# A fused four-stage conditional network in float32: tile 1's adapter product moved in front of its expert product, and fc1's second half turned by VectorE instead of TensorE

## The diff under test

The adapter product l1a of tile 1 and its h1 and h1_sum steps go from round 1 to round 2, still ahead of l0. fc1's second half is no longer transposed by TensorE in round 2: GpSimd loads it in 32x32 blocks at the plan's "diag" stage, with eight DMAs, and VectorE transposes it in place; the high part and the remainder are then taken from SBUF, ahead of l1a in the plan. Of the lora steps of batch entry 0, the VectorE transpose goes from round 4 to 5, lora_a_lo from 7 to 6, lora_b from 5 to 6, lora_b_lo from 7 to 8. The filling products at the start multiply zeros, set first by GpSimd, in place of the identity, and there are seven instead of six.

```diff
-WARM_UP = 6
+WARM_UP = 7
...
+    put(2, "fc1_turn", fc1_1)
+    for name in ("w_hi", "w_lo"):
+        put(2, name, fc1_1)
+    for at, piece in ((0, fc2_0), (1, fc2_1)):
-    for at, piece in ((0, fc2_0), (1, fc2_1), (2, fc1_1)):
...
-    for batch, at in ((0, (4, 4, 7, 5, 7)), (1, (27, 27, 28, 29, 30))):
+    for batch, at in ((0, (5, 4, 6, 6, 8)), (1, (27, 27, 28, 29, 30))):
         for n, name in enumerate(("lora_t", "lora_a", "lora_a_lo", "lora_b", "lora_b_lo")):
             put(at[n], name, batch)
-    for at, name in ((1, "l1a"), (1, "h1"), (1, "h1_sum"), (2, "h1_hi"), (2, "h1_lo"), (2, "l0"), (2, "x1_copy"), (3, "l1b"), (3, "s"), (3, "stats"),
+    for at, name in ((2, "l1a"), (2, "h1"), (2, "h1_sum"), (2, "h1_hi"), (2, "h1_lo"), (2, "l0"), (2, "x1_copy"), (3, "l1b"), (3, "s"), (3, "stats"),
                      (4, "centre"), (4, "x2_tok"), (6, "ln_out"), (6, "x2_hi"), (7, "x2_lo"), (7, "x2")):
         put(at, name, 1)
...
+FC1_LATE = (0, "fc1_1")
...
+                if SLOT[PIECES[n]] == SLOT[FC1_LATE]:
+                    sp.wait_ge(plain_lo, BY_DVE.index(FC1_LATE) + 1)
...
-            load_piece(PIECE_NO[(0, "fc1_1")])
...
-                mm(bank[:, 0:P], ident[:], ident[:], start=True, stop=True)
-            pe.wait_ge(ident_ready, 1)
+                mm(bank[:, 0:P], out_tok[:, 0, 0:P], out_tok[:, 0, 0:P], start=True, stop=True)
+            pe.wait_ge(filler_ready, 1)
             for n in range(WARM_UP):
                 keep_busy(acc[:, 0])
+            pe.wait_ge(ident_ready, 1)
...
+                    if arg == FC1_LATE:
+                        act.wait_ge(fc1_turned, 1)
+                        source = raw[:, SLOT[arg]]
...
+                elif name == "fc1_turn":
+                    dve.wait_ge(fc1_loaded, 16 * K * QUARTERS)
+                    v.transpose(raw[:, SLOT[arg]], raw[:, SLOT[arg]]).then_inc(fc1_turned, 1)
...
-                    source = pair(("w_plain", arg))
+                    source = raw[:, SLOT[arg]] if arg == FC1_LATE else pair(("w_plain", arg))
...
+            g.memset(out_tok[:, 0, 0:P], 0.0).then_inc(filler_ready, 1)
...
+                if name == "diag":
+                    rows = fc1_w[HALF:F, :].rearrange("(b r) (k a c) -> k a r b c", r=BLOCK, k=K, c=BLOCK)
+                    parts = raw[:, SLOT[FC1_LATE]].rearrange("p (k b c) -> p k b c", k=K, c=BLOCK)
+                    for k in range(K):
+                        for a in range(QUARTERS):
+                            pool.dma_start(parts[a * BLOCK:(a + 1) * BLOCK, k], rows[k, a]).then_inc(fc1_loaded, 16)
```

## The computation

```python
x = x + (einsum('bnh,boh->bno', x, W0[i]) + b0[i])                       # layer 0: expert linear, 256x256
h = relu(einsum('bsh,bha->bsa', x, W1[j]) + b1[j])                       # layer 1: adapter 256 -> 64 -> 256, layer norm
x = x + layernorm(x + einsum('bsa,bah->bsh', h, W2[j]) + b2[j]) * gamma[j] + beta[j]
h = gelu(einsum('bnd,hd->bnh', x, fc1_w) + fc1_b)                        # layer 2: 256 -> 1024 -> 192 shared + 64 expert
x = x + concat([h @ fc2_w.T + fc2_b, h @ We[k].T + be[k]])
h = relu(x @ wi.T + 2 * lora_common(x) + 2 * lora_expert[i](x))          # layer 3: 256 -> 1024 -> 256 with rank 16 + 16
x = x + (h @ wo.T + 2 * lora_common(h) + 2 * lora_expert[i](h))
```

## The kernel as it stood

| what | before |
|---|---|
| median of three runs (lowest, highest) | 233.78 us (233.56, 233.96) |
| profiled execution, its own time / its span | 233.51 us / 231.8 us |
| TensorE (PE) busy | 224.9 us, 97% |
| VectorE (DVE) busy | 142.3 us, 61% |
| ScalarE (ACT) busy | 110.3 us, 48% |
| GpSimd (POOL) busy | 33.7 us, 15% |
| chain that ended last | PE 77%, DVE 10%, DMA 4%, issue 3%, ACT 2% |
| granted TensorE clock | full in all 40 slices |

### One profiled run, no edit

The page is one execution under the profiler, slowest core; times in us unless marked ns, Lnnn a source line. Parts: engine busy times, 40 slices in busy tenths (PEclk is TensorE's granted clock), DMA queues, the critical chain, the costliest instruction groups (busy, mean ns, idle before and its releaser), DMA issues.

```text
span 231.8 us, 3358 instructions
## 1 busy us (share of the span) xinstructions
PE 224.9 (97%) x1124; PEld 187.3 (81%) x1124; DVE 142.3 (61%) x236; ACT 110.3 (48%) x180; POOL 33.7 (15%) x34
## 2 busy tenths in 40 slices
PE   7999999989999999999999999999999999999993
PEld 6988798867888888688898888888888888889993
DVE  1676767997758939985679846363734493226222
ACT  2636874866647563237674623264466352222220
POOL 2920002202004440500000100000043421000000
PEclk9999999999999999999999999999999999999999
DMA  4499574446457111551050013100320002304102
GB/s 142 121 350 119 73 106 108 69 69 101 66 87 123 28 16 17 81 77 14 3 84 8 0 29 49 17 0 0 48 45 0 0 0 42 45 7 66 27 0 90
DMA packets 73303, 13.49 MB, mean 58 GB/s; under 512 B 68910, under 2 KB 72838, under 8 KB 73286
## 3 DMA queue, kind: packets, MB, share of 16 engines
q1 hardware_dynamic: 72534, 12.74, 31.0%
q10 hardware_dynamic: 528, 0.52, 0.6%
q0 software_dynamic: 224, 0.01, 0.1%
HBM read 10.11 MB, written 2.10 MB: 53 GB/s over the span
## 4 chain that ended last, share of the span: by engine, by line
PE 77%; DVE 10%; DMA 4%; issue 3%; ACT 2%; POOL 1%; POOLq 1%; DVEq 0%; SPq 0%
PE hid_ps L742 12%; PE hid_ps L744 11%; PE hid_ps L743 11%; PE acc L742 10%; PE acc L743 10%; PE acc L744 9%; DMA bias_raw<-in_L_cond_experts_b_dram 3%; PE acc L963 1%; PE acc L962 1%; DVE stats L1266 1%; PE acc L961 1%; DVE hid_lo L1165 1%; DMA idx<-in_itok_B_dram 1%; PE pairs L747 1%; PE pairs L857 1%
## 5 line engine op out<-in xcount | busy, mean ns | idle before, releaser
L1151 ACT ACTIVATE hid_hi<-hid_ps 128x512 fp32r<-128x512 f32 x32 | 19.1, 597 | 56.6 <-PE hid_ps L744 56.6
L1344 DVE SCALAR_TENSOR_TENSOR hid_lo<-hid_ps,hid_hi 128x512 fp32r<-128x512 f32 x32 | 21.9, 684 | 31.7 <-ACT hid_hi L1151 31.7
L1146 ACT ACTIVATE hid_hi<-hid_ps,bias 128x512 fp32r<-128x512 f32 x32 | 22.0, 688 | 36.1 <-PE hid_ps L744 36.0
L1165 DVE TENSOR_TENSOR hid_lo<-hid,hid_hi 128x512 fp32r<-128x512 f32 x32 | 22.0, 691 | 12.9 <-ACT hid L1149 12.8
L742 PE MATMUL hid_ps<-res_hi,fc_hi 128*128 128x512 f32 x64 | 25.7, 401 | 1.0 <-DVE res_lo L1304 1.0
L742 PE MATMUL hid_ps<-res_hi,wi_hi 128*128 128x512 f32 x64 | 25.6, 400 | 0.2
L742 PE MATMUL acc<-hid_hi,fc_hi 128*128 128x512 f32 x64 | 25.7, 401 | 0.0
L744 PE MATMUL hid_ps<-res_hi,fc_lo 128*128 128x512 f32 x64 | 25.4, 396 | 0.0
L743 PE MATMUL acc<-hid_lo,fc_hi 128*128 128x512 f32 x64 | 25.4, 396 | 0.0
L744 PE MATMUL hid_ps<-res_hi,wi_lo 128*128 128x512 f32 x64 | 25.3, 396 | 0.0
L743 PE MATMUL hid_ps<-res_lo,fc_hi 128*128 128x512 f32 x64 | 25.3, 396 | 0.0
(11 more groups left out here) (193 smaller groups left out, 439.6 us busy)
## 6 DMA issues: line engine op xcount, KB each, us to landing
raw<-in_L_cond_fc_w_dram SPq DMA_DIRECT2D x3, 512.0 KB, 7.1
out_dram<-out_tok SPq DMA_DIRECT2D x24, 64.0 KB, 2.0
raw<-in_L_cond_wi_dram SPq DMA_DIRECT2D x16, 64.0 KB, 2.3
raw<-in_L_cond_wo_dram SPq DMA_DIRECT2D x32, 32.0 KB, 2.0
x_tok<-in_x_dram SPq DMA_DIRECT2D x16, 64.0 KB, 2.4
x_tok<-x_tok SPq DMA_DIRECT2D x32, 32.0 KB, 2.0
x_tok<-in_x_dram ACTq DMA_DIRECT2D x1, 512.0 KB, 3.5
raw<-in_L_cond_weight_dram SPq DMA_DIRECT2D x2, 256.0 KB, 3.7
```

What stands on the lines that cost most here:

```text
L1146: fn(dst, hid_ps[:, arg % 2], ACT.Gelu, bias=bias_fc1(j)).then_inc(hid_hi_s, 1)
L1151: fn(dst, hid_ps[:, arg % 2], ACT.Relu).then_inc(hid_hi_s, 1)
L1165: return v.tensor_tensor(lo, whole, hi.bitcast(F32), ALU.subtract)
L1344: v.scalar_tensor_tensor(out=hid_lo[:, s], in0=hid_ps[:, arg % 2], scalar=0.0, in1=hid_hi[:, s].bitcast(F32), op0=ALU.max, op1=ALU.subtrac ...
```

## A guess before measuring

TensorE was taken to bound the kernel, with VectorE's queue setting its wait before round 8. 1.03 us off, 1.0 of new wait and 1.0 of old wait off gave near 1.0 us gained: 232.8 us, range 231.8 to 234.2.

## Timing with the edit

About level: a run takes 0.33% less time than it did.

The changed kernel took 232.97 us (median of 20 runs, 232.25 to 233.62) against 233.68 us (20 runs, 233.31 to 234.12) before: a ratio of 0.9967, 95% interval 0.9959 to 0.9976. That is 0.33% faster, 0.7 to 0.8 us. The profiled execution took 232.58 us with a span of 230.9 us.

The account below looks back on a forecast made before the run.

Parts of the forecast that it names:

- a new wait of 1.0 us in front of l1b: TensorE reaches l1b at about 34.4 us, h1's remainder comes at about 35.4; the 1.0 us wait eats the transposes' gain.
- tile 1's residual sum starts where it did: After l1b, tile 1's residual sum keeps its old start; VectorE then has no idle time up to the x2 remainder.
- The eight transposes: Eight transposes leave TensorE, 1.03 us by their row; VectorE gets a block transpose of 1.24 us.
- The old wait in front of round 8: TensorE's 1.0 us wait for the x2 remainder, before tile 1's first layer-2 product, comes off.
- zeros, the seventh filler and the early lora moves: Filling products at the start and early lora steps: they change nothing that TensorE waits for.
- the remainder of x2 comes 1.0 to 1.5 us sooner: On VectorE, one lora step of 1.48 us leaves the stretch before the x2 remainder, which comes 1.0 to 1.5 us sooner.
- next to no wait for TensorE in front of round 8: With the x2 remainder sooner, TensorE hardly waits before round 8, and the kernel's end moves with it.
- GpSimd takes 2 us to issue each block load: Counter-case: eight block loads land near 35 us, l1b about 4.5 us late, about 236.5 us; slower by over 0.2%: 0.18.

Follow-up runs that it names:

- the new start alone: Kernel before with only the filling products changed: zeros set by GpSimd instead of the identity, seven instead of six; 233.72 us against 233.58 us, ratio 1.0011.

## Review

### Why the prediction was right, and which terms were mis-sized

**The main cause.** The gain comes from VectorE's queue ahead of tile 1's first layer-2 product, in round 8. A lora step of 1.48 us no longer stands in it. In the kernel before, TensorE stood there 0.96 us for the remainder of x2, behind a VectorE queue without idle time:

```profile
48.63 1.48 DVE L1320 SCALAR_TENSOR_TENSOR lb<-lb_raw,lb 32x1280 fp32r<-32x1280 f32 x1
...
50.15 1.41 DVE L1304 SCALAR_TENSOR_TENSOR res_lo<-pairs,bias,res_hi 128x512 fp32r<-128x512 f32 x2
...
51.04 0.47 PE L742 MATMUL hid_ps<-res_hi,fc_hi 128*128 128x512 f32 x1 [0.96 <-DVE res_lo L1304]
```

With the four lora moves alone the kernel took 232.61 us against 233.88 us, 1.2 us faster (ratio 0.9948), and the wait was gone. With everything of the change but the lora moves it took 234.56 us, 0.8 us slower than before (ratio 1.0034), and the wait was back at 1.0 us. The four moves were not separated by a run; that it is the one step is read from the traces. From the residual sum to the remainder of x2 VectorE's queue took 14.11 us before and 14.12 us with the lora steps put back, but 12.59 us in the changed kernel, 1.5 us less, and that is the step's place (48.63 to 50.15). The other parts of the change, together, cost: TensorE reaches round 8 later by 0.36 us with them alone.

**Forecast: a new wait of 1.0 us in front of l1b eats the transposes' saving, and tile 1's residual sum starts where it did.** The wait and its cause were right, its price was not. h1's remainder was expected at about 35.4 us and came at 35.50; TensorE was expected there at about 34.4 us, and it was free at 34.42 (the product before started at 34.19, and they follow each other every 0.23 us). The recorded wait was 1.06 us. With the order in round 2 changed so that h1 goes ahead of fc1's high part and remainder, and not one operation more or fewer, the kernel took 232.05 us against 233.88 us (ratio 0.9915), 1.2 us below the changed kernel by the ratios. With l1a and its h1 steps back in round 1 instead it took 231.94 us (0.9913). The residual sum did not start where it did, at 36.04 us, but at 36.39.

**The mis-sized terms.** The forecast added up the length of a group of products and two recorded waits. What they are worth is read from start to start, counted from the first up product of the same execution:

- The eight transposes, 1.03 us in the forecast, are worth 0.88. The group's 1.03 us overlaps with the product behind it, which started after 0.79 us (28.81 to 29.60) and then took 0.09 longer than its like. With the transposes gone and l1a and h1 in round 1 as before, the second product of l0, the expert product behind them, came 0.88 us sooner. In the changed kernel 0.08 us of a wait for fc2's remainder went too, 0.96 us in all.
- The new wait in front of l1b, 1.0 us in the forecast, cost 1.30: l1b started 1.23 us after 34.42, and its first product held the next one 0.07 us longer. This is the largest miss. With h1 put first the second product of l1b came 1.29 us sooner than in the changed kernel.
- The old wait in front of round 8, 1.0 us in the forecast, gave back 1.12 up to that product's start and 0.08 behind it.

So what the transposes gave did not balance the new wait: 1.30 less 0.96 is a loss of 0.34 us, where the forecast had it even, and with the lora steps put back the stretch from the first up product to that of round 8 was indeed 0.36 us longer than before. Together with the old wait that makes 0.78 us gained; the stretch shows 0.88. The rest is a gap of about 0.1 us in round 6 of the kernel before, which went here; with the new start alone it went too, so it may belong to the execution. That 1.0 was so near is in part luck, for the misses went both ways.

**Forecast: zeros, the seventh filler and the early lora moves change nothing that TensorE waits for.** In the stretch that holds. The new start alone left it at 29.93 us against 29.91, and no wait for an early lora step appears. By the clock the new start was 0.1% slower by itself, 233.72 against 233.58 us (interval of the ratio 1.0002 to 1.0021), which may be why the whole change gained 0.7 to 0.8 us and not 0.88; that is not shown.

**Forecast: the remainder of x2 comes 1.0 to 1.5 us sooner and the wait in front of round 8 goes.** Right: 48.98 us instead of 50.15, and the product at 50.17 instead of 51.04 without a wait. VectorE's queue was as full as before, 11.87 of 12 us busy from 38 to 50 us; what changed is what stood in it.

**Which queue came last there.** The forecast had next to no wait for TensorE in front of round 8, and there was none. The first half of the x2 remainder was ready near 49.7 us by an estimate (start 48.98, half of its 1.40), TensorE came at 50.17: TensorE's own queue, with the time lost at l1b in it, had become the later one. That is why taking that wait away paid in full, 1.2 us: TensorE came sooner, and since l1b also releases the residual sum, VectorE's chain came sooner with it. With l1a back in round 1 the remainder started 26.63 us behind the first up product, and 27.84 in the changed kernel.

**Forecast against it: GpSimd takes 2 us to issue each block load, and they come late.** They did not. Eight loads took 5.24 us to issue, 0.65 us each, and landed 4.4 us after issue (median); the last was issued by 22.5 us and the block transpose ran at 29.11 us without waiting. By its access pattern each load is 512 runs of 128 bytes. The Trainium skill ("DMA: Bandwidth & Descriptors", the anatomy of a DMA on the GpSimd path) says that many descriptors can be emitted before their number shows in the cost. The trace agrees for the issue, 0.65 us against 0.48 us for a load of a single row. By the fit in the same section of the Trainium skill a load of 64 KB would take an estimated 2.15 us. The trace has 4.4 us, with other loads under way, and the measurement decides.

### What to carry to other kernels

When a tile's front is laid into another tile's products, look up what stands ahead of its steps in each engine's queue: moving a 1.48 us step behind the point where TensorE waits gained 1.2 us (with three more lora steps moved in the same run), and putting 3.5 us of weight preparation ahead of a chain that needed none of it cost 1.2 us. Work taken off the bounding engine is worth what the starts behind it move by, 0.88 us here and not the 1.03 us of its group, and only if the engines that take it over don't hold up the next operand. Try each part alone; here the part that looked like the change cost time, and a side move carried it.

### What the runs showed that was not expected

- **A tiny transfer held TensorE in the prologue by 0 to 1.6 us.** The last of the bias rows (0.2 KB, issued by GpSimd near 9 us, beside loads of half a megabyte) lands 6.0 to 7.8 us later, just when TensorE wants to turn them. The wait was 0.20 us in the kernel before, none in the changed one, 0.65 us with the lora moves alone, 1.00 with the lora steps put back, 1.58 with l1a back in round 1, 0.85 with h1 ahead of fc1 and none with the new start alone. The timeline with l1a back in round 1:

```profile
17.04 0.20 PE L754 MATMUL hid_ps<-ident,bias_raw 12*128 12x12 f32 x1 [1.58 <-DMA bias_raw<-in_L_cond_experts_b_dram]
```

  That is one execution of each kernel, so whether the wait goes with the kernel, by the new order of loads, or with the execution stays open. The one shown took 233.07 us, the highest of that kernel's six, while their median is 231.94; the wait is the likely reason.
- **A wait costs more than its record.** From the second half of round 7's up product to the start of round 8's it was 2.11 us with the lora moves alone (48.35 to 50.46) and 3.23 us before (47.81 to 51.04). The difference is 1.12 us, for a wait recorded as 0.96; the product behind it then started 0.31 us later, not 0.23, which makes 1.20. The wait of 1.06 us in front of l1b cost 1.30 in the same way.
- **Starting the fillers 0.5 us sooner moved nothing behind them.** They began at 1.14 us instead of 1.66, at the full granted clock either way, and the first real product, which waits for its transfer, stood at 4.37 us in the changed kernel and 4.30 with the new start alone, 4.46 before.
